# Attention scores on TensorE: q and k in two float32r parts in half of the array's rows, for three bf16 parts in all of them

## What was changed

q and k are each split into two float32r parts (high and low) instead of three bf16 ones. Three products of 16 rows make 48 contraction rows, and two rows for the maximum make 50. Of each pair of heads one lies in rows 0 to 49 and the other in rows 64 to 113. The order of maximum blocks is changed to heads 1, 0, 3, 2 within each kind of block, so that it alternates with score units of heads 0, 1, 2, 3. Units of the narrowest diagonal step hold two heads of one half where they held four. The second copy on ScalarE and the third part on GpSimd fall away; the maxima take two GpSimd steps instead of four and are transposed as float32. The parked tensors have 4-byte elements.

```diff
-PARTS = 3
+PARTS = 2
 PROWS = PARTS * HD
-SLOTS = 6
-KROWS = SLOTS * HD
+KROWS = 3 * HD
 BROWS = KROWS + PARTS
+PAIR = 2
+HALF = P // PAIR
...
-    _n = {0: 1, 1: 1, 2: 2, 3: 4}[_r]
-    UNITS += [(_s, _h, _n, CH - _r * P) for _h in range(0, HG, _n)]
+    _n = {0: 1, 1: 1, 2: 2, 3: 2}[_r]
+    UNITS += [(_s, _h, _n, CH - _r * P) for _h in range(HG // _n)]
...
 def max_units_of_chunk(k):
     c = k % NC
-    for h in range(HG):
-        yield k, h, "diag", 0, 0
-        yield k, h, "odd", 0, 0
-        yield k, h, "even", 0, 0
-        for kc in range(c):
-            for r in range(4):
-                yield k, h, "full", r, kc
+    kinds = [("diag", 0, 0), ("odd", 0, 0), ("even", 0, 0)] + [("full", r, kc) for kc in range(c) for r in range(4)]
+    for kind, r, kc in kinds:
+        for h in (1, 0, 3, 2):
+            yield k, h, kind, r, kc
...
-    q_park = nc.dram_tensor("q_parts", (PROWS, H, T), bf16, kind="Internal").ap()
-    k_park = nc.dram_tensor("k_parts", (PROWS + PARTS, H, T), bf16, kind="Internal").ap()
+    q_park = nc.dram_tensor("q_parts", (PROWS, H, T), f32, kind="Internal").ap()
+    k_park = nc.dram_tensor("k_parts", (PROWS + PARTS, H, T), f32, kind="Internal").ap()
...
-        negr = sb("negr", [P, HG, 4])
-        negp = sb("negp", [P, HG, PARTS, 4], bf16)
-        nrow = sb("nrow", [PARTS * HG * 4, 3, P], bf16)
+        negp = sb("negp", [P, HG, PARTS, 4])
...
-        kst = [view(R1, 8192 * i, 4096, bf16).rearrange("p (h t) -> p h t", h=HG) for i in range(2)]
-        qst = [view(R1, 8192 * i + 4096, 4096, bf16).rearrange("p (h t) -> p h t", h=HG) for i in range(2)]
+        qk_store = nc.alloc_sbuf_tensor_at("qk_store", [P, 2, 2, HG // PAIR, T], f32r, offset=R1_at)
+        def head_rows(operand, g, h, rows, tokens):
+            at = HALF * (h % PAIR)
+            return qk_store[at + rows.start:at + rows.stop, g % 2, operand, h // PAIR, tokens]
+        def k_of(g, h, rows, tokens):
+            return head_rows(0, g, h, slice(0, rows), tokens)
+        def q_of(g, h, rows, tokens):
+            return head_rows(1, g, h, slice(0, rows), tokens)
...
         def load_group(eng, g, tokens, loaded):
-            heads = slice(HG * g, HG * g + HG)
-            for a, n, at in ((0, 48, 0), (48, 16, 0), (64, 32, 0)):
-                eng.dma_start(qst[g % 2][a:a + n, :, tokens], q_park[at:at + n, heads, tokens]).then_inc(loaded, 16)
-            for a, n, at in ((0, 48, 0), (48, 32, 16), (80, 16, 32), (96, 3, 48)):
-                eng.dma_start(kst[g % 2][a:a + n, :, tokens], k_park[at:at + n, heads, tokens]).then_inc(loaded, 16)
+            for half in range(PAIR):
+                heads = slice(HG * g + half, HG * g + HG, PAIR)
+                for operand, park, pieces in ((1, q_park, ((0, 32, 0), (32, 16, 16))), (0, k_park, ((0, 16, 16), (16, 32, 0)))):
+                    for a, n, at in pieces:
+                        eng.dma_start(qk_store[HALF * half + a:HALF * half + a + n, g % 2, operand, :, tokens].bitcast(f32),
+                                      park[at:at + n, heads, tokens]).then_inc(loaded, 16)
+                if g < 2:
+                    eng.dma_start(qk_store[HALF * half + KROWS:HALF * half + BROWS, g % 2, 0, :, tokens].bitcast(f32),
+                                  k_park[PROWS:PROWS + PARTS, heads, tokens]).then_inc(loaded, 16)
+        def group_loads(g):
+            return 16 * (10 if g < 2 else 8)
...
-                        first, third = ((0, 4), (2, 0))[qk]
                         sp.wait_ge(s_p1, i + 1)
-                        sp.dma_start(park[:, first:first + 4, tokens], rope_parts[set_of(i)]).then_inc(s_pk[set_of(i)], 16)
-                        sp.wait_ge(s_p2[qk], c + 1)
-                        sp.dma_start(park[:, third:third + 2, tokens],
-                                     rope_rest[set_of(i)].rearrange("p (x t) -> p x t", t=CH)).then_inc(s_pk[set_of(i)], 16)
+                        sp.dma_start(park[:, :, tokens], rope_prod[set_of(i)]).then_inc(s_pk[set_of(i)], 16)
...
-                    return qst[g % 2][0:KROWS, h, i * P:(i + 1) * P]
+                    return q_of(g, h, KROWS, slice(i * P, (i + 1) * P))
                 def kt(i, n):
-                    return kst[g % 2][0:KROWS, h, i * P:(i + n) * P]
+                    return k_of(g, h, KROWS, slice(i * P, (i + n) * P))
                 if kind == "rows":
                     pe.wait_ge(s_nm, k + 1)
-                    last = tr(ps[0:PARTS * HG * 4, bank, 0:P // 2].bitcast(bf16),
-                              negp[:, :, :, :].rearrange("p h s t -> p (h s t)"), identb[:, :])
+                    last = tr(ps[0:PARTS * HG * 4, bank, 0:P], negp[:, :, :, :].rearrange("p h s t -> p (h s t)"), ident[:, :])
...
-                    last = mm(bank[:, i * w:(i + 1) * w], kst[g % 2][0:BROWS, h0 + i, j * P:(j + 1) * P],
-                              qst[g % 2][0:BROWS, h0 + i, (c + 1) * CH - w:(c + 1) * CH],
+                    h = h0 + PAIR * i
+                    last = mm(bank[:, i * w:(i + 1) * w], k_of(g, h, BROWS, slice(j * P, (j + 1) * P)),
+                              q_of(g, h, BROWS, slice((c + 1) * CH - w, (c + 1) * CH)),
...
-            def first_part(i):
+            def high_part(i):
                 act.wait_ge(s_rr, i + 1)
-                nc.scalar.copy(rope_part[set_of(i)][i % 2], rope_out[set_of(i)]).then_inc(s_p0, 1)
-            def second_part(i):
-                act.wait_ge(s_r2, i + 1)
-                nc.scalar.copy(rope_part[set_of(i)][1 - i % 2], rope_out[set_of(i)]).then_inc(s_p1, 1)
+                nc.scalar.copy(rope_high[set_of(i)].bitcast(f32r), rope_low[set_of(i)]).then_inc(s_p0, 1)
...
-                A(Eb[s % ESLOTS][:, h0:h0 + n, 0:w], ps[:, u % NST, 0:n * w].rearrange("p (n w) -> p n w", n=n),
+                A(Eb[s % ESLOTS][:, h0:h0 + PAIR * (n - 1) + 1:PAIR, 0:w], ps[:, u % NST, 0:n * w].rearrange("p (n w) -> p n w", n=n),
...
-            def third_part(i):
-                pool.wait_ge(s_p1, i + 1)
-                G.tensor_tensor(out=rope_rest[set_of(i)], in0=rope_out[set_of(i)], in1=rope_part[set_of(i)][1 - i % 2],
-                                op=ALU.subtract).then_inc(s_p2[i % 2], 1)
...
-                G.tensor_copy(negp[:, :, 0, :], negm[:, :, :]).then_inc(s_own_nm, 1)
-                pool.wait_ge(s_own_nm, 3 * k + 1)
-                G.tensor_tensor(out=negr[:, :, :], in0=negm[:, :, :], in1=negp[:, :, 0, :], op=ALU.subtract).then_inc(s_own_nm, 1)
-                pool.wait_ge(s_own_nm, 3 * k + 2)
-                G.tensor_copy(negp[:, :, 1, :], negr[:, :, :]).then_inc(s_own_nm, 1)
-                pool.wait_ge(s_own_nm, 3 * k + 3)
-                G.tensor_tensor(out=negp[:, :, 2, :], in0=negr[:, :, :], in1=negp[:, :, 1, :], op=ALU.subtract).then_inc(s_nm, 1)
+                G.tensor_copy(negp[:, :, 0, :].bitcast(f32r), negm[:, :, :]).then_inc(s_own_nm, 1)
+                pool.wait_ge(s_own_nm, k + 1)
+                G.tensor_tensor(out=negp[:, :, 1, :], in0=negm[:, :, :], in1=negp[:, :, 0, :], op=ALU.subtract).then_inc(s_nm, 1)
...
-                V.tensor_tensor(out=rope_out[set_of(i)], in0=rope_out[set_of(i)], in1=rope_part[set_of(i)][i % 2],
-                                op=ALU.subtract).then_inc(s_r2, 1)
+                V.tensor_tensor(out=rope_low[set_of(i)], in0=rope_low[set_of(i)], in1=rope_high[set_of(i)],
+                                op=ALU.subtract).then_inc(s_p1, 1)
```

More of the change, by code:

```diff
@@ L221, in set_parked @@
 def set_parked(i):
-    return 32 * (i // RSETS + 1)
+    return 16 * (i // RSETS + 1)
 def adaln_block(nc, x, Wq, Wk, Wv, Wo, norm_gamma, slot_gamma, slot_embeds, w1, b1, w2, b2, cond, wmod,
                 rope_cos, rope_sin, ident_in, mask_in, maskT_in, out):
-    f32, bf16 = mybir.dt.float32, mybir.dt.bfloat16
+    f32, bf16, f32r = mybir.dt.float32, mybir.dt.bfloat16, mybir.dt.float32r
     ALU, ACT, AX = mybir.AluOpType, mybir.ActivationFunctionType, mybir.AxisListType
-    q_park = nc.dram_tensor("q_parts", (PROWS, H, T), bf16, kind="Internal").ap()
-    k_park = nc.dram_tensor("k_parts", (PROWS + PARTS, H, T), bf16, kind="Internal").ap()
+    q_park = nc.dram_tensor("q_parts", (PROWS, H, T), f32, kind="Internal").ap()
+    k_park = nc.dram_tensor("k_parts", (PROWS + PARTS, H, T), f32, kind="Internal").ap()
     negc_park = nc.dram_tensor("negated_token_maxima", (NT, OWN), f32, kind="Internal").ap()
@@ L287, in adaln_block @@
         diag = sb("diag", [P, 4, P])
+        nrow = diag[0:PARTS * HG * 4, 0:3, :]
         table = sb("table", [P, 2, T])
+        R1_at = nc.sbuf_base
         R1 = sb("R1", [P, 16384])
@@ L316, in adaln_block @@
         rope_prod = [v.rearrange("p (n t) -> p n t", t=CH) for v in rope]
[L317 to L320, removed]
+        rope_low = [v[:, 0:1024] for v in rope]
+        rope_high = [v[:, 1024:2048] for v in rope]
         OT = view(R3, 0, 4096).rearrange("p (k t) -> p k t", k=KD)
@@ L357, in adaln_block @@
         pmask = view(R2, 3072, 512)
```

(49 more changed lines are left out.)

## What the kernel has to compute

```python
# x (4, 2048, 256), H = 16 heads of hd = 16
h = layernorm(x) * (1 + ca) + sa
q, k, v = heads of h @ Wq.T, h @ Wk.T, h @ Wv.T        # float32
q, k = rope(q), rope(k)
scores = einsum('bhqd,bhkd->bhqk', q, k) / sqrt(hd)    # causal mask
attn = softmax(scores, axis=-1)
x = x + ga * (einsum('bhqk,bhkd->bhqd', attn, v) @ Wo.T)
h = layernorm(x) * (1 + cb) + sb
x = x + gb * soft_moe(h)      # 8 experts of 128 slots, hidden size 1024
```

## The kernel as it stood

| | before |
|---|---|
| median of 3 runs | 793.92 us |
| lowest, highest | 793.4, 794.22 us |
| span of the profiled execution | 790.5 us, its slowest core (785.2 to 790.5 over the cores) |
| TensorE matmul busy | 735.9 us (93%) |
| TensorE weight loads busy | 374.3 us (47%), beside matmuls |
| VectorE busy | 554.9 us (70%) |
| ScalarE busy | 407.5 us (52%) |
| GpSimd busy | 130.0 us (16%) |
| moved by DMA | 51.69 MB in 32921 packets |

### One profiled run, no edit

How to read it: one execution, slowest core, us unless ns; L and a number is a source line. 1 busy time by engine, 2 the same in 40 slices (tenths; PEclk the granted TensorE clock), 3 DMA queues, 4 the chain that set the end, 5 groups by cost and what they waited for, 6 DMA issues and landing times.

```text
span 790.5 us, 11324 instructions; the slowest of 8 cores (785.2 to 790.5 us)
## 1 busy us (share of the span) xinstructions
PE 735.9 (93%) x4374; PEld 374.3 (47%) x4374; DVE 554.9 (70%) x1013; ACT 407.5 (52%) x772; POOL 130.0 (16%) x131
## 2 busy tenths in 40 slices
PE   3888889599999999999999999999999989999998
PEld 3454433224344444344343443552544434469986
DVE  3688699498888878788977888576189499810022
ACT  1355345366767767666766777467333442452210
POOL 3389200003100000000000000033060084100000
PEclk9999899799999999999999999999999999999999
DMA  7756400900027000082000300010000014527601
GB/s 192 236 168 190 134 2 2 148 15 4 1 41 127 25 1 2 1 126 40 1 3 1 108 2 1 8 34 0 1 15 1 0 28 140 178 107 248 231 14 40
DMA packets 32921, 51.69 MB, mean 65 GB/s; under 512 B 2800, under 2 KB 27883, under 8 KB 32155
## 3 DMA queue, kind: packets, MB, share of 16 engines
q1 hardware_dynamic: 30276, 39.01, 15.5%
q10 hardware_dynamic: 2304, 10.91, 8.1%
q0 software_dynamic: 288, 1.05, 0.5%
HBM read 42.17 MB, written 7.54 MB: 63 GB/s over the span
## 4 chain that ended last, share of the span: by engine, by line
PE 70%; DVE 16%; POOL 4%; DMA 3%; issue 3%; ACT 3%; SPq 1%; ACTq 0%; DVEq 0%
PE ps L844 15%; PE ps L824 12%; PE ps L733 9%; DVE pm L1528 8%; PE ps L954 7%; PE ps L1060 4%; PE ps L744 4%; PE ps L1072 4%; DVE R L1758 2%; DVE R L1764 2%; PE ps L889 2%; DMA R<-in_L_attn_Wq_dram 2%; POOL R L1334 2%; ACT R L1197 2%; PE ps L828 2%
## 5 line engine op out<-in xcount | busy, mean ns | idle before, releaser
L1528 DVE TENSOR_REDUCE pm<-ps 128x1 f32<-128x512 f32 (+4 forms) x640 | 342.2, 601 | 66.8 <-PE ps L733 42.4
L1197 ACT ACTIVATE R<-ps 128x512 f32<-128x512 f32 (+1 forms) x560 | 291.5, 597 | 168.5 <-PE ps L824 109.7
L824 PE MATMUL ps<-R 99*128 99x512 bf16 (+3 forms) x640 | 207.6, 350 | 11.5 <-DMA R<-nrow 9.0
L733 PE MATMUL ps<-R 96*128 96x512 bf16 x384 | 143.6, 386 | 3.9 <-DVE pm L1528 2.7
L844 PE MATMUL ps<-R 128*17 128x512 f32 (+3 forms) x1280 | 132.9, 534 | 0.0
L824 PEld LDWEIGHTS ps<-R 99*128 99x128 bf16 x640 | 60.3, 97 | 62.8 <-ACT R L1197 28.1
L733 PEld LDWEIGHTS ps<-R 96*128 96x128 bf16 x384 | 37.1, 98 | 77.1 <-DVE pm L1528 45.2
L1342 POOL CAST negp<-negm 128x16 bf16<-128x16 f32 x16 | 3.1, 196 | 388.1 <-DVE negm L1547 388.1
L844 PEld LDWEIGHTS ps<-R 128*17 128x17 f32 x1280 | 29.6, 97 | 70.2 <-issue 44.2
L1036 PE MATMUL ps<-R 128*128 128x512 f32 x128 | 59.2, 623 | 3.1 <-ACT R L1274 3.1
L954 PE MATMUL ps<-snT,R 128*128 128x512 f32 x128 | 58.6, 602 | 0.0
(11 more groups left out here) (159 smaller groups left out, 840.6 us busy)
## 6 DMA issues: line engine op xcount, KB each, us to landing
R<-in_L_ffn_w_dram SPq DMA_DIRECT2D x16, 1024.0 KB, 6.7
R<-q_parts ACTq DMA_DIRECT2D x3, 768.0 KB
R<-k_parts ACTq DMA_DIRECT2D x3, 768.0 KB
q_parts<-R SPq DMA_DIRECT2D x4, 512.0 KB, 3.6
k_parts<-R SPq DMA_DIRECT2D x4, 512.0 KB, 3.2
R<-in_L_attn_x_dram SPq DMA_DIRECT2D x1, 2048.0 KB, 9.8
R<-q_parts ACTq DMA_DIRECT2D x3, 512.0 KB
R<-k_parts ACTq DMA_DIRECT2D x3, 512.0 KB
```

The costliest lines, as they stand in the source:

```text
L733: last = mm(ps[:, bank, :], qt(4 * c + r), kt(4 * kc, 4), start=True, stop=True)
L824: last = mm(bank[:, i * w:(i + 1) * w], kst[g % 2][0:BROWS, h0 + i, j * P:(j + 1) * P], qst[g % 2][0:BROWS, h0 + i, (c + 1) * CH - w:(c + ...
L1197: A(Eb[s % ESLOTS][:, h0:h0 + n, 0:w], ps[:, u % NST, 0:n * w].rearrange("p (n w) -> p n w", n=n), ACT.Exp, scale=SCALE).then_inc(s_ex, 1)
L1528: mx = lambda o, i: V.tensor_reduce(o, i, AX.X, ALU.max)
```

## Expected

TensorE was taken to bound the attention stage; 40 us saved there until VectorE limits, 4 in the last chunk, 2 in the prologue, less 2 or 3, made 44 us less: 750 us, between 728 and 792.

## Measured

The changed kernel takes 977.2 us, the median of 4 runs (967.2 to 982.5), against 794.0 us before. It is 183 us slower. Its slowest core, core 5, spans 980.7 us.

What follows compares the result with a forecast made beforehand.

Steps and rivals of the forecast that it cites:

- TensorE bounds the attention stage: Attention stage, 180 to 540 us: TensorE busy 354.5 of 360 us, VectorE 296.9, ScalarE 245.6, at a granted clock of 1.00.
- Float32r streams one column a cycle: Score and maximum matmuls: float32r assumed to run at one column a cycle, as bf16; no profile row had such a matmul.
- The strongest danger it named: Float32r matmuls of 512 columns take 0.46 us, narrow ones cost 15 us: about 809 us; chance of slower 0.17.
- Two heads in two halves overlap: Attention stage: neighbouring matmuls of different row halves overlap, as the weighing's four column groups do at 0.12 us apiece.
- the step that gave all 832 wide matmuls this pace: 448 score units and 384 maximum blocks go from 0.22 to about 0.12 us each: 85 us less of TensorE.
- a pace of 0.116 us: Loading of 4-byte weights becomes the limit: 29.6 us for 256 loads, 0.116 us each.
- VectorE takes over at 93% busy, 40 us saved: Of 70 us freed on TensorE, 40 are saved: VectorE's unchanged 296.9 us at 93% busy make 320 of the 360 us.
- The narrow matmuls cost 0.06 us more each: Diagonal blocks: 256 matmuls of 128 columns may cost 0.06 us more each, 15 us.
- The small terms: Outside the main attention stretch: prologue without the third part about 2 us, last chunk perhaps 4 saved; 2 or 3 taken back.
- the last chunk: 540 to 580 us, with VectorE at 13 and ScalarE at 19 of 40 us: perhaps 4 us more saved.
- the packets: More packets for the 4-byte parked rows, together with 16 further exponentials, take back 2 or 3 us.
- the 16 exponentials: 16 further exponentials, together with more packets for the 4-byte parked rows, take back 2 or 3 us.

## Looking back

### Why the prediction was wrong

The prediction was 750 us, between 728 and 792; the kernel took 977.2 us.

**The main cause.** The halves put gaps between the matmuls in which the array streams nothing, and because of them the granted clock of TensorE fell to its lower level, 1.2 GHz, for about half of the attention stage. The stage went from 465 to 639 us (medians over the cores), and 309 us of it were at 1.2 GHz, where before it was 0 to 14 us. Without the lower level the stage would have gone from 464 to 485 us, an estimate from its length less half of the time at 1.2 GHz: about 21 us of the 174 are gaps and waits as such, and about 153 us, more than four fifths, are what the clock took for them. There are two kinds of gap: a change of the array's division between a half, all rows and the column groups of the weighing costs 0.10 to 0.12 us, and behind such a change or a wait the load of 4-byte weights stands open for another 0.10 us. Each was reduced by itself. With the mask matmuls moved into the head's own half, so that 405 of 667 changes went, the kernel took 847.3 us, with 130 us at 1.2 GHz. With two-byte operands in place of float32r, so that no load stood open for 0.10 us, it took 855.3 us, with 127. With both it took 806.4 us. That idle time and not the number type or the unused rows moves the clock is shown from both sides: float32r through all rows kept it at 0.99 (834.5 us), and 448 matmuls added to the changed kernel, in half of the rows like the rest, cut the time at 1.2 GHz from 309 to 192 us and cost 14 us for 95 us of columns. The same 448 added to the kernel with both repairs cut it from 108 to 61 us.

**TensorE bounds the attention stage: right.** After the change it does so still: 87% of the chain of work that ended last is TensorE, against 70% before.

**Float32r streams one column a cycle: right.** The prediction called this an assumption. Through all rows the wide matmuls start 0.23 us apart, against 0.22 for bf16. The strongest danger it named, a rate of half that, did not occur; the loss came another way, which it did not name.

**Two heads in two halves overlap: right, and in this kernel worth nothing.** The two matmuls of a pair start together, and where pair follows pair the next starts 0.23 us later, 0.12 us a matmul as forecast. But the step that gave all 832 wide matmuls this pace, and so freed 85 us of TensorE (832 x 0.10 is 83), failed. It priced the weight load as a pace of 0.116 us that overlaps with matmuls, by analogy with the f32 products of the experts. Behind a change of the division or a wait the load stands in front instead: a 512-column matmul lasts 0.50 us there, and 0.40 with two-byte operands. And the step left out what lies between a half and the whole array: a change costs 0.10 to 0.12 us each way (0.33 us from score unit to mask for 0.21 us of columns). The trace of before already had 189 such changes, most of them around the weighing, for instance 0.31 us from a 512-column score matmul to the first of the weighing; the mask matmuls of the diagonal blocks made them 667. A pair with its mask takes 0.58 us at full clock, against 0.50 us for the three in turn before. The Trainium skill, page "TensorEngine Tiling (Array Packing)", section "Key Properties", says that changing the tiling mode, not just the tile, drains TensorE. The traces agree, with 0.10 to 0.12 us a change.

**The weight load and the rows it goes to.** The Trainium skill, page "TensorE: Matmul & The Clock Gate", section "The mechanism", says in one place that a load overlaps matmuls in flight only where the row group differs, and in another that it may also go ahead into a background buffer for weights. Here bf16 loads for all rows hid behind matmuls in all rows, at 0.22 us from start to start, and so did float32r loads at 0.23. The measurement decides: the rows did not matter. With float32r through all rows as well as in the halves, the load hid behind a running matmul of the same division and stood open behind a run of weighing (0.34 us to the next start). Why it is not hidden there was not tried.

**The clock: the step that was missing, and the one that decided.** The sum was made at the clock of before, 1.00 in the stretch that it was taken from, and asked only for the busy time. Behind rounds of pair and mask that stream 0.27 of 0.58 us the clock fell, with TensorE busy 3.40 of 3.40 us by the profile. The Trainium skill, page "TensorE: Matmul & The Clock Gate", section "What's actually happening", says that "the default state is throttled, and activity releases the throttle". The traces agree: with matmuls added to the changed kernel the clock of the stage rose from 0.76 to 0.84.

**VectorE takes over at 93% busy, 40 us saved: not reached, though not far off at full clock.** With two-byte operands and the masks in the half, VectorE was busy 378.5 of 486.2 us, 78%, or 89% of the 426 us that this core would have needed at full clock (an estimate). By the same estimate the median stage took 428 us against 464 before, 36 of the 40 us hoped for, but 108 us at 1.2 GHz took more than that back. And VectorE was not alone: pairs hand both engines their work in bursts and then the weighing hands them none; in 360 us TensorE waited 47.6 us for ScalarE and 30.9 for VectorE before score and maximum matmuls, and pairs started 0.49 us apart where they waited for ScalarE.

**The narrow matmuls cost 0.06 us more each: right.** With float32r through all rows the 128-column ones start 0.113 us apart, against 0.055 before.

**The small terms.** The prologue gave nothing that matters: on the slowest cores the first score unit starts at 89.3 us, against 89.4. The last part of the kernel takes 232.1 us, against 233.8. The terms for the last chunk, the packets and the 16 exponentials were not measured apart.

### What to carry to other kernels

A saving in TensorE time has to be checked for what it leaves between the matmuls: in this kernel gaps of 0.10 to 0.12 us between matmuls brought the clock down to its lower level for 309 of 639 us, and the saving turned into a loss several times the size of the gaps. Count the changes between row halves, the whole array and column groups before dividing the array, and keep what accumulates onto a tiled product (here the mask) in the same division. "Busy" does not show any of this; starts on the timeline against columns over 2.4 GHz do, and so does an untouched group, like the weighing, whose mean grew from 595 to 846 ns.

### What the runs showed of the hardware

- A change between 64 rows and 128 rows, either way, added 0.10 to 0.12 us at full clock.
- A float32r matmul of 512 columns started 0.23 us behind the one before it, a column a cycle. The load of its 128 weight columns was hidden there, in all rows and in the halves alike; behind a run of weighing or a wait it added 0.10 us in both, and in the halves behind a full-array mask.
- Two matmuls of 512 columns in the two row halves started together, and the next pair 0.23 us later.
- The granted clock of the attention stage was 0.99 with float32r through all rows and 0.76 with the same type in halves; adding 448 matmuls to the latter raised it to 0.84.
- A granted clock of 0.81 stood on six of eight cores of the kernel before until 188 us, with 512-column matmuls 0.26 us apart; the attention stage took no longer on them (464 to 465 us, against 467 on the other two).
- TensorE showed 98% busy at a mean clock of 0.73.
